# Rows of later states placed ahead of the sums in a selective scan, down products one tile behind, and VectorE's additions and normalising in another order

### What does this kernel compute?

```python
def ffn(x):                       # 2048 rows, E = 8, F = 512, top 2
    topw, sel = top_k(softmax(x @ gate_w.T), 2);  topw /= topw.sum(-1)
    hact = up * gelu(gate)        # gate, up = the halves of x @ gate_up_w[e].T
    return sum over the two experts of topw * (hact @ down_w[e].T)

def mamba(x):                     # D = 128, N = 16 states, 4 taps
    x_in, z = split(x @ W_in.T)
    gate  = silu(causal_conv(x_in) + b_conv) * z
    delta = softplus(gate @ W_dt.T + b_dt)
    B, C  = split(gate @ W_xproj.T)
    h_t[d, n] = exp(delta * A)[t, d, n] * h_{t-1}[d, n] + delta * B[t, n] * gate[t, d]
    y = sum over n of h[t, d, n] * C[t, n]
    return (layernorm(y + x) * gamma + beta) @ W_out.T + b_out

x = x + 0.5 * ffn(layernorm(x))
x = x + mamba(layernorm(x))
x = x + 0.5 * ffn(layernorm(x))
```

### Which lines change?

`DOWN_AFTER` goes from 2 to 1: in step i TensorE multiplies tile i-1 with its down weights, not tile i-2, and the special case of two down products in the last step but one is gone. In the scans TensorE makes the rows for states n+4 and n+5 before the sums of n-1 and n, not after the sum of n. The first spread of B waits for one group fewer of turned rows. VectorE's order before the scans changes: `normalise(1, 1)` goes ahead of `add_hi(0, 3)`, and `normalise(1, 2)` and `gate_product(0)` go ahead of `add_hi(0, 4)`.

```diff
-TURN_AHEAD, DOWN_AFTER = 2, 2
+TURN_AHEAD, DOWN_AFTER = 2, 1
...
-    if isinstance(i, int) and i == NT - 2:
-        return 2, 1
-    if isinstance(i, int) and i == NT - 1:
-        return 1,
     return DOWN_AFTER,
...
                 def feed(q, n):
-                    if n % 2:
-                        fill_odd(q + (n + TURN_LAG) // N, (n + TURN_LAG) % N)
-                        spread_b(q + (n + B_LAG) // N, (n + B_LAG) % N)
+
+                    fill_odd(q + (n + TURN_LAG) // N, (n + TURN_LAG) % N)
+                    spread_b(q + (n + B_LAG) // N, (n + B_LAG) % N)
...
                 pe.wait_ge(bc_ready, 1)
+                pe.wait_ge(xnT_ready, 2 * GROUPS - 1)
+                spread_b(0, 0)
                 pe.wait_ge(xnT_ready, 2 * GROUPS)
-                spread_b(0, 0)
                 spread_b(0, 1, PREP_BANK)
...
-                for n in range(N):
-                    sum_states(0, n, True)
-                    prepare(0, n)
-                    feed(0, n)
-                for q in range(1, GROUPS - 1):
-                    for n in range(N):
-                        sum_states(q, n, False)
-                        prepare(q, n)
+                for q in range(GROUPS - 1):
+                    for n in range(1, N, 2):
                         feed(q, n)
+                        for m in (n - 1, n):
+                            sum_states(q, m, q == 0)
+                            prepare(q, m)
...
-                for n in range(N):
...
-                    sum_states(GROUPS - 1, n, False)
-                    if n % 2 and n + TURN_LAG < N:
+                for n in range(1, N, 2):
+                    if n + TURN_LAG < N:
                         fill_odd(GROUPS - 1, n + TURN_LAG)
-                    if n % 2 and n + B_LAG < N:
+                    if n + B_LAG < N:
                         spread_b(GROUPS - 1, n + B_LAG)
+                    for m in (n - 1, n):
...
+                        sum_states(GROUPS - 1, m, False)
...
                 add_lo(0, 3)
+                normalise(1, 1)
                 add_hi(0, 3)
-                normalise(1, 1)
                 moved_statistics(3)
                 add_lo(0, 4)
+                normalise(1, 2)
+                gate_product(0)
                 add_hi(0, 4)
-                normalise(1, 2)
                 dve.wait_ge(x_moved, len(PIECES[0]))
-                gate_product(0)
                 input_statistics(PIECES[0][4][0])
```

More of the change, by code:

```diff
@@ L42 @@
 LOOPS = (NT - TAIL - HEAD) // UNROLL
-TURN_AHEAD, DOWN_AFTER = 2, 2
+TURN_AHEAD, DOWN_AFTER = 2, 1
 X_SLOTS, W_SLOTS, H_SLOTS = 3, 3, 3
-assert TURN_AHEAD == 2 and DOWN_AFTER == 2 and TURN_AHEAD < TAIL and DOWN_AFTER <= HEAD
+assert TURN_AHEAD == 2 and DOWN_AFTER == 1 and TURN_AHEAD < TAIL and DOWN_AFTER <= HEAD
 PUT_AFTER = RING + TURN_AHEAD + DOWN_AFTER
@@ L114 @@
 assert GU == 2 * FC * D
-assert LO_TILES <= NT - 1 and DOWN_AFTER == 2 and TAIL > 2 and HEAD > 0
+assert LO_TILES <= NT - 1 and DOWN_AFTER == 1 and TAIL > 2 and HEAD > 0
 assert HEAD + LOOPS * UNROLL == NT - TAIL and UNROLL % RING == 0 and UNROLL % 6 == 0
@@ L1268, in through_out_gate @@
                     m.then_inc(out_rows_made, 1)
-                for n in range(N):
[L1271 to L1283, removed]
-                    sum_states(GROUPS - 1, n, False)
-                    if n % 2 and n + TURN_LAG < N:
+                for n in range(1, N, 2):
+                    if n + TURN_LAG < N:
                         fill_odd(GROUPS - 1, n + TURN_LAG)
-                    if n % 2 and n + B_LAG < N:
+                    if n + B_LAG < N:
                         spread_b(GROUPS - 1, n + B_LAG)
+                    for m in (n - 1, n):
+                        if m == ROWS_FROM:
+                            pe.wait_ge(yT_ready, GROUPS - 1)
+                            pe.wait_ge(router_copied, 2)
+                        if ROWS_FROM <= m < ROWS_FROM + ROWS_STEPS:
+                            for i in range(C // ROWS_STEPS):
+                                r = old_rows((m - ROWS_FROM) * (C // ROWS_STEPS) + i)
+                            r.then_inc(rows_made, 1)
+                        if m == N - 3:
+                            pe.wait_ge(bx_ready, GROUPS * len(PLAIN))
+                            pe.wait_ge(u_copied, GROUPS)
+                            y_rows(0)
+                            y_rows(1)
+                            through_out_gate(0)
+                        sum_states(GROUPS - 1, m, False)
                 pe.wait_ge(yvar_ready, 1)
```

### What does the profiler show before the change?

One profiled execution on the slowest core, in us unless ns is written; L12 is line 12 of the kernel. 1 busy time (PEld: TensorE's weight loads), 2 busy tenths in 40 slices (PEclk: granted clock), 3 DMA queues, 4 the chain that ended last, 5 costly groups with the idle time before them and its releaser, 6 DMA issues.

```text
span 430.6 us, 10184 instructions
## 1 busy us (share of the span) xinstructions
PE 391.0 (91%) x2668; PEld 306.7 (71%) x2669; DVE 294.9 (68%) x774; ACT 237.2 (55%) x626; POOL 276.5 (64%) x271
## 2 busy tenths in 40 slices
PE   8679999999999799999989989993799999999990
PEld 6349999999999344443533435672499999999990
DVE  4765655555556968979879979889655555555564
ACT  3635444444444459975958958139454444444430
POOL 2147777777734213896888879767477767777341
PEclk9869999999999999998999999998899999999996
DMA  7953111111233006644454545001221111112125
GB/s 255 382 194 91 51 47 43 51 49 45 45 119 93 19 0 191 202 146 145 149 146 144 162 141 153 2 2 49 68 57 46 51 43 46 46 44 43 43 101 195
DMA packets 21598, 41.97 MB, mean 97 GB/s; under 512 B 4605, under 2 KB 6148, under 8 KB 21312
## 3 DMA queue, kind: packets, MB, share of 16 engines
q1 hardware_dynamic: 16576, 32.29, 23.4%
q0 software_dynamic: 4992, 9.32, 7.9%
HBM read 34.12 MB, written 8.39 MB: 99 GB/s over the span
## 4 chain that ended last, share of the span: by engine, by line
PE 66%; DVE 10%; issue 8%; POOL 7%; DMA 4%; ACT 3%; POOLq 0%; DVEq 0%; SPq 0%; ACTq 0%
PE ps L1034 32%; PE ps L1059 15%; PE ps L1195 6%; POOL shared L617 5%; PE ps L1029 2%; PE ps L1104 2%; DMA xg<-xn_rows,get_i 1%; PE ps L1168 1%; DVE ring_space L1639 1%; DMA gate<-expert_rows 1%; PE ps L1175 1%; PE ps L958 1%; POOL xn L594 1%; PE ps L984 1%; DVE x L1556 1%
## 5 line engine op out<-in xcount | busy, mean ns | idle before, releaser
L1034 PE MATMUL ps<-xT,w_now 128*128 128x128 f32 x1248 | 152.6, 275 | 0.9 <-ACT xT L717 0.7
L1034 PEld LDWEIGHTS ps<-xT,w_now 128*128 128x128 f32 x1248 | 145.8, 192 | 1.7 <-ACT xT L717 1.1
L1515 DVE TENSOR_TENSOR hidden<-ps,hidden 128x256 f32<-128x256 f32 x156 | 59.0, 420 | 84.8 <-PE ps L1034 84.7
L565 POOL DMA_INDIRECT expert_rows<-ysb,put_i x78 | 80.3, 1030 | 48.2 <-DVE ysb L1523 25.7
L734 ACT ACTIVATE hidden<-ps 128x256 f32<-128x256 f32 x156 | 51.3, 381 | 105.7 <-PE ps L1034 105.6
L557 POOL DMA_INDIRECT xg<-xn_rows,get_i x78 | 80.6, 1033 | 41.9 <-issue 15.2
L1059 PE MATMUL ps<-w_down,hidden 128*128 x624 | 82.0, 275 | 0.0
L617 POOL TENSOR_TENSOR shared<-ring_space,w_now 128x512 f32<-128x512 f32 x48 | 60.5, 1270 | 29.4 <-DVE ring_space L1639 15.1
L1059 PEld LDWEIGHTS ps<-w_down,hidden 128*128 128x128 f32 x624 | 75.7, 192 | 0.0
L1195 PE MATMUL ps<-shared,consts 128*128 128x512 f32 x128 | 67.6, 633 | 6.1 <-POOL shared L617 6.0
L727 ACT COPY w_now<-w_gate_up 128x512 f32 x78 | 48.1, 620 | 6.4 <-issue 6.4
(11 more groups left out here) (197 smaller groups left out, 423.3 us busy)
## 6 DMA issues: line engine op xcount, KB each, us to landing
w_now<-c_rows SPq DMA_DIRECT2D x48, 256.0 KB, 3.3
w_gate_up<-in_experts SPq DMA_DIRECT2D x8, 512.0 KB, 8.9
shared<-c_rows SPq DMA_DIRECT2D x16, 256.0 KB, 3.6
xn_rows<-xn SPq DMA_DIRECT2D x8, 256.0 KB, 4.3
w_down<-in_experts SPq DMA_DIRECT2D x1, 2048.0 KB, 11.9
ring_space<-expert_rows SPq DMA_DIRECT2D x2, 1024.0 KB, 5.0
xg<-xn_rows,get_i POOLq DMA_INDIRECT x78, 2.7
expert_rows<-ysb,put_i POOLq DMA_INDIRECT x78, 2.3
```

Source lines behind the costliest of these rows:

```text
L565: pool.indirect_dma_start(out=y_dram[l], in_=ysb[:, t % RING, :], in_offset=None, out_offset=bass.IndirectOffsetOnAxis(ap=put_i[:, t:t + 1 ...
L1034: m = pe.matmul(ps[:, bank, f * P:(f + 1) * P], w_now[:, slot % W_SLOTS, first + f * P:first + (f + 1) * P], xT[:, slot % X_SLOTS, :], sta ...
L1515: dve.tensor_tensor(hact[:, slot % H_SLOTS, half], ps[:, UP_BANK[slot % 2], half], gelu[:, slot % 2, half], ALU.mult).then_inc(hact_done, 1)
```

### How fast was the old version?

| | before |
|---|---|
| median of 3 runs | 432.86 us (431.44 to 433.69) |
| the profiled execution: its own time | 432.42 us |
| the profiled execution: span | 430.6 us |
| TensorE (PE) busy, share of the span | 391.0 us, 91% |
| VectorE (DVE) busy | 294.9 us, 68% |
| GpSimd (POOL) busy | 276.5 us, 64% |
| ScalarE (ACT) busy | 237.2 us, 55% |
| mean granted TensorE clock | 0.969 |

### What was expected?

No engine was taken as full in the scans, TensorE and VectorE nearly; a circle of waits through TensorE's program order cost time. 432.9 - 5 (scans) - 1.2 (before them) = 426.7, plus about 0.8 given back: 427.5 us, range 423.5 to 431.5.

### What happened to the run time?

New time over old: 1.0234, so slower.

The changed kernel took 443.2 us (439.7 to 444.5, 4 runs) against 432.5 us before (431.4 to 433.7, 4 runs): 1.0234 times as long, 95% interval 1.0163 to 1.0305. It is slower by some 10 us; 427.5 us had been forecast. In the profiled execution (441.98 us, span 440.2 us) the mean granted TensorE clock is 0.949, where it had been 0.969.

What follows compares the result with a forecast made beforehand.

Steps and rivals of the forecast that it cites:

- VectorE's waits at the change of groups go: In the scans, VectorE's waits for rows of B, 6.6 us in four waits of about 2 us, could nearly all go.
- This is worth 5 us: In the scans, 1.5 to 2 us gained at each of three changes of groups, TensorE having 2.0 us idle per middle group.
- The other waits lie mostly in the last group … order gives nothing there: VectorE's other waits for rows of B (4.6 us) lie mostly where TensorE is busy all 24 us; no gain.
- Rows ahead of sums take that queueing away: In the scans, rows of B for later states no longer queue on TensorE behind sums that wait for GpSimd; about 5 us.
- The 0.8 us that the forecast gave back: In the scans, about 0.8 us lost as sums now wait behind rows that themselves wait for scans.
- The strongest way to the slower side: In the scans, TensorE stands before a row whose bank VectorE still reads, sums 1 to 2 us later: 436 us; slower 0.08.
- GpSimd's ring: GpSimd's ring of four in the scans, said in the slower case to wait for late sums in each group.
- Normalising ahead of an addition, 0.9 us: Before the scans, normalising group 1 ahead of a 1.1 us addition releases TensorE, which waited 0.89 us for it.
- The first spread, 0.4 us: Before the scans, the first spread no longer waits for ScalarE (0.77 us), worth about 0.4 us beyond the normalising gain.
- Down products, 0: In both layers, the same number of down products, back to back at the end, one moved to the start: 0 gain.

### Why was the prediction wrong?

The main cause of the measured outcome: in each pair of states the change put the rows of B and turned products for later states not only ahead of two sums but also ahead of the next group's projection to B and C, which TensorE does right behind the sum of state 2. ScalarE has to copy that projection at a fixed place of its order, waited 9.7 us for it (1.1 us before), and everything that it made later was late: the scaled products, for which TensorE stood idle, then the projection to delta and VectorE's rows. Behind TensorE's idle times the granted clock fell to 0.5. With this projection alone moved ahead of the rows, the kernel took 432.3 us, not 443.2; with it alone made late in the kernel before, 438.4 us, not 433.05. A second, smaller cause was the very first pair of states, where TensorE stood for a product of ScalarE's with two sums ready; with that pair in the old order too the kernel took 430.2 us. Why the clock fell behind some idle times and not behind others like them stays open.

Point by point:

- **VectorE's waits at the change of groups go.** Forecast: nearly all of 6.6 us, read as four waits of about 2 us. Right as a mechanism, though only three of them (6.1 us) stand at a change of groups and the fourth, 0.5 us, at the start of the scans: the sum fell to 0.8 us in the changed kernel. With the projection and the first pair back in time a middle group took 27.3 us against 28.2 at full clock with the old order.
- **This is worth 5 us.** Wrong in size: with those two places put right, each interval with a change of groups gave 0.8 or 0.9 us, under 3 us together, and the kernel as a whole 2.9 us (430.2 against 433.05). The idle time of TensorE, 2.0 us in a group, was taken as if nearly all of it could be won.
- **"The other waits lie mostly in the last group … order gives nothing there."** Misread, without weight for the outcome: of those 4.6 us only 1.8 lie in the last group, and VectorE had no such wait there in the changed kernel, which took 39.3 us, not 40.2, from GpSimd's last addition to delta to the first product with the output weights.
- **"Rows ahead of sums take that queueing away."** This is the step that failed. The forecast counted who waits for rows and sums, but not the third thing in TensorE's queue, the projections, nor who waits for them: a term put at nothing, which measured 9.7 us of waiting on ScalarE where there had been 1.1. The price stood in no row of before, since there ScalarE waited 1.1 us in all. What could have been read is the order: the rows made in the pair of states 2 and 3, those for states 7 and 8, need the scan of state 3 and a row of B that VectorE multiplies only behind the scan of state 4, so the projection, until then free to go once the sum of state 2 was done, became bound to VectorE two states on. ScalarE's copy of it stood behind the scan of state 4 as well, so that this order left nothing to hide the delay. The 0.8 us that the forecast gave back was for sums that wait behind rows, not for this.
- **TensorE's clock.** The forecast had no term for it. In the changed kernel it was at the lower level for about 18 us of the scans (granted 0.80 over the 26 us from 164 us, 0.94 over each of the two 30 us behind), before for about 4 us. With twenty matmuls that compute nothing put into the idle places the clock stayed at 1.00 in the scans and the kernel took 436.6 us, 6.6 us less. What was left at full clock, 436.6 against 432.2 us, is the order's own cost, 4.4 us. (The added matmuls seem to cost nothing themselves: a middle group took 29.3 us with them, and 29.3 us without them where the clock held by itself.)
- **The strongest way to the slower side** had sums that come late, with GpSimd's ring and the addition of y waiting for them, 3 us more, 436 us. Sums did come late, and GpSimd waited 14.4 us for them. But with the projection alone moved ahead of the rows this fell to 6.9 us and the loss was gone, the sums still behind the rows. So the direction was seen, and the link was another one.
- **At the very start** TensorE now stood 2.18 us for ScalarE's first scaled product, with two sums ready. The same kind of miss: a wait put in front of work that is ready. With the old order in this one pair the kernel took 437.3 us, 5.9 us less, part of it because the clock then stayed up in later groups too; why it held there is open.
- **Normalising ahead of an addition, 0.9 us.** As forecast, as far as is known: from the last down product to the first projection 13.9 us, not 14.9, and 13.8 to 14.0 us in the other five kernels that have the new order on VectorE, 14.9 in the one that has not. All six also have the down products one tile behind; neither was taken back by itself. **The first spread, 0.4 us.** Not there for the first scan, which began 8.7 us behind that projection in both kernels.
- **Down products, 0.** Right: with the order of the scans put back, and the down products and VectorE's new order kept, the kernel took 432.15 us against 432.2 (0.9993, 0.9966 to 1.0021). The 0.9 us ahead of the scans cannot be seen in that time either. The 1.4 us that the second layer's tiles lost in the changed kernel's trace are not the down products': these tiles take about 110.1 us in the three traces where the clock holds in the first of them, two of them with the new down products, and about 111.4 us in the five where it falls, one of them with the old. The shorter end is no effect either, since it varies from 8.9 to 12.1 us among the traces of kernels with the same code there.

The program order that all this hangs on agrees with the Trainium skill: PSUM — Partial Sum Buffer, under "Engine vs sequencer instructions", says that matmuls start and complete in program order, while a weight load may overlap matmuls in flight. The trace agrees: two sums that were ready stood 2.18 us behind a turned product that was not. On the clock, TensorE: Matmul & The Clock Gate in the Trainium skill, under "HAM oscillation — how this bites in real kernels", tells of a kernel in which a wait that recurs in each step lets the clock fall again in each. The changed kernel's trace agrees: behind the same wait of 1.7 us in each of three groups four matmuls of the sums took 3.33, 3.33 and 3.68 us, 1.98 at full clock. The kernel with the old order in the first pair disagrees: the same waits are there, and the clock stayed up behind them.

### What carries over to other kernels?

Before work is moved ahead in an engine's queue, list all that now stands behind it, not only what it is meant to overtake, and for each of these the engine that waits for it and the place in that engine's own order; a short product that feeds another engine at a fixed place is the one to keep early. Something put ahead should not wait for anything later than what it displaces was waiting for, where an engine stands waiting for the displaced work; the sums had slack here and could be passed, the projection had none. Where TensorE is near its limit, a new idle time of 2 us can cost as much or more by the clock behind it than by itself (6.6 us by the clock here, 4.4 us at full clock), so look at the granted clock before the waits are added up; and a move that loses as a whole can pay once the one or two instructions that it should not have passed are put back (430.2 us here, where the whole change gave 443.2).

### What did the runs show of the hardware?

- TensorE's clock can fall behind an idle time of about 2 us: after 2.18 us without a matmul it was at half rate, in the window from 172 to 176 us at 0.50 throughout. It does not always fall: behind two idle times of 1.71 and 1.72 us, with the same instructions around them, two sums took 3.33 us in the changed kernel and 1.99 us in the kernel with the old order in the first pair.
- Nor does it need an idle time of that length. In the kernel before it fell behind a row of short ones: between 189 and 199 us TensorE was idle for at most 0.51 us at a time, and the granted clock was 0.85 from 196 to 200 us and 0.72 from 200 to 204 us. In these traces the length of the idle time alone does not tell whether the clock falls; the granted clock has to be read.
- Twenty matmuls that compute nothing, four ahead of each of five turned products of ScalarE's (one at the start of the scans, one in each group), kept the granted clock at 1.00 through the scans and made the kernel 6.6 us faster (443.2 to 436.6 us).
